# Spilling a score slot in two halves and adding adjacency quadrants one step later, in a graph network kernel on one Trainium2 core

## Chip, cores and metric

The kernel runs on one core of a Trainium2 chip. The metric is the device time of one execution in microseconds (us), as the median of several runs. A profiled execution gives the trace from which the rows below are taken.

## What is computed

The reference has 4096 nodes with 256 features and a dense 4096 x 4096 adjacency of zeros and ones. One layer of graph attention with 4 heads (64 features each) is applied twice with the same attention matrix, and is followed by three hops over the adjacency. Cut to what matters:

```
sig = sigmoid(f1[:, :, None] + f2[:, None, :])     # 4 heads x 4096 x 4096
att = softmax of sig over the neighbours, 0 elsewhere
Xa  = einsum('hij,hjd->hid', att, Xw)              # first application
...  batchnorm, MLP with elu, batchnorm
Y   = einsum('hij,hjd->hid', att, Yh)              # second application
...  elu, MLP, batchnorm, layernorm
out = x @ w[0];  p = x
for idx in 1, 2, 3:
    p = adj @ p;  out = out + p @ w[idx]           # hops
result = layernorm(x + out)
```

Both patterns of the layer are the adjacency itself, so one masked softmax serves for both.

## The kernel before

The program is written by hand, engine by engine: each engine has its own list of instructions, and semaphores order them. SyncE (SP) issues most DMAs, in the order in which they stand in its list; a wait in that list holds up everything behind it.

**The first application** is the first 970 us or so. It runs over 4 blocks (a half of the 4096 targets, 2048 of them, times a pair of heads; `b` = 0 to 3), each with 8 iterations `j` of 4 steps `t`, a step being a tile of 128 sources. A step works in its slot of `ring`, [128, 4 slots, 2 heads, 2048] f32. ScalarE (ACT, `scores`, line 884) writes tanh for head 0 and head 1 (line 905), and between the two the exp of the step before over both heads (line 882). VectorE (DVE, `mask_scores`, line 1150) multiplies each head by the mask of bytes `mask8` (line 1158), one instruction a head, each of which adds 1 to `masked[t]`. TensorE (PE, `step`, line 641) multiplies the slot into psA (line 654) and into the denominators (line 663), and sets `contracted[t]`.

The slots of odd steps (t = 1, 3) are also stored to DRAM, in `scores_scratch` (`spill`, line 363, 2 MB each), for the second application, which loads them back (line 485) instead of computing them anew. Before ACT writes an odd slot again it waits for `spilled[t]` and `contracted[t]` (lines 890 to 892). In block 0 SP runs `keep_bytes` (line 367), which also loads the f32 adjacency (line 336) and stores it as bytes (line 377); there a spill is issued in the step after its own. In blocks 1 to 3 it runs `read_masks` (line 425). In each step this waits until both heads are masked, loads the mask of the step two further on into the slot of `mask8` that has come free (`load_mask`, line 361), then, in odd steps, issues the spill (line 364). POOL converts the other half of the adjacency in blocks 1 and 2 (line 1722).

**The sums of adjacency quadrants.** The hops multiply with a scheme of 7 products for 8 quadrants and need five sums of quadrants of the byte adjacency. They are made in blocks 2 and 3, one unit an iteration, 16 units. SP's `sum_stage` (line 415) follows each step of `read_masks`: at t = 0 it stores the last two sums of the unit before and loads four quarters into `quarter_in` (line 406, 256 KB each), at t = 2 it stores the first three (line 413). DVE's `sum_quarters` (line 1261) follows the masks of the step: at t = 1 it waits for the quarters and makes three sums (lines 1271 to 1273), at t = 3 it makes the other two with two flips and two additions (lines 1277 to 1281). The fifth sum uses the buffer of the first, so DVE waits at t = 3 for the store of the first. In the first 8 steps of a block DVE has other work behind the masks too: it reads out the block before, inverts the denominators (line 1226), scales and takes statistics (the list `end_parts`).

In the profile's names adj8_scratch is adj_scratch, sums8 is sums, mask8 is mask, f1_rows is f_rows. A 2 MB spill is 128 rows of 16 KB.

Of the kernel before, what the change touches and what calls it, by code (L numbers as in the profile page):

```python
# [22 lines left out]
U8 = mybir.dt.uint8  # L23
I32 = mybir.dt.int32
ds = bass.ds

P = 128
# [6 lines left out]
SPAN = 2048  # L34
HALVES = N // SPAN
BLOCKS = HALVES * PAIRS
BANK = 512
STEPS = 4
ITERS = NT // STEPS
APP = BLOCKS * ITERS  # L40
# [4 lines left out]
START = 1  # L45
# [34 lines left out]
def gnn_kernel(nc, xT, adjT, head_w, head_wT, v12, params, enc_wT, dec_wT, hop_w, out):  # L80
# [5 lines left out]
    scores_dram = nc.dram_tensor("scores_scratch", [APP, 2, P, 2 * SPAN], F32, kind="Internal").ap()  # L86
# [48 lines left out]
    att = placer(region)  # L135
# [3 lines left out]
    ring = att("ring", [P, STEPS, 2, SPAN])  # L139
# [37 lines left out]
    spare = placer(mask_at)  # L177
    quarter_in = spare("quarter_in", [P, 4, STEPS * BANK], U8, 1)
    sums8 = [spare(f"sums8_{k}", [P, STEPS * BANK], U8, 1) for k in range(4)]
    sums8.append(sums8[0])  # L180
    prd = placer(early_hop)
    yT = prd("yT", [P, 2, PAIRS, CHUNK])
    products = [prd("products0", [P, CT, HOPS * F]), prd("products1", [P, CT, HOPS * F])]
# [2 lines left out]
    with ctx:  # L186
# [6 lines left out]
        def slots(name, n=2):  # L193
            return [sem(f"{name}{i}") for i in range(n)]
# [29 lines left out]
        masked = slots("masked", STEPS)  # L224
        lhs_ready = slots("lhs_ready", STEPS)
        contracted = slots("contracted", STEPS)
        spilled = slots("spilled", STEPS)
# [63 lines left out]
        sums_stored = [*adj8_out, last_stored]  # L291
        quarters_read, quarters_summed, flipped = adj_in[0], *adj8_ready[0:2]

        def sums_before(o):
            return 16 * ITERS + START if o < SUMS - 1 else 0
# [38 lines left out]
        def _(sp):  # L334
# [25 lines left out]
            def load_mask(at, t, slot):  # L360
                sp.dma_start(mask8[:, slot].rearrange("p (h x) -> p h x", h=QUARTERS), at).then_inc(mask_in[t], 16)

            def spill(it, t):
                sp.dma_start(scores_dram[ds(it, 1), t // 2].rearrange("a p x -> p (a x)"),
                             ring[:, t].rearrange("p h i -> p (h i)")).then_inc(spilled[t], 16)

            def keep_bytes(j):

# [27 lines left out]
                if last:  # L396
                    spill(j, STEPS - 1)
# [17 lines left out]
            def sum_stage(b, j, t):  # L415

                q = (b - PAIRS) * ITERS + j
                if t == 0:
                    if q:
                        store_sums(q - 1, (3, 4))  # L420
                    load_quarters(q)
                elif t == 2:
                    store_sums(q, (0, 2, 1))

            def read_masks(b, j, last):

                it = b * ITERS + j
                for t in range(STEPS):

                    ahead, then = t + 2 - STEPS * (t >= 2), j + (t >= 2)  # L430
                    half = b // PAIRS
                    if last and t >= 2:
                        half, then = (b + 1) // PAIRS, 0
                    sp.wait_ge(masked[t], 2 * it + 2)
                    if half < HALVES:
                        if half and isinstance(then, int) and then % 2 == 0 and ahead == 0:
                            sp.wait_ge(converted[then // 2], 16 * 2 * STEPS)
                        load_mask(adj8_step(half, then, ahead), ahead, t % 2)
                    if t % 2:
                        spill(it, t)  # L440
                    if b >= PAIRS:
                        sum_stage(b, j, t)

# [48 lines left out]
                             ).then_inc(inv_in, 16)  # L492

            for t in (1, 3):
                sp.wait_ge(spilled[t], 16 * APP + START)
                sp.wait_ge(masked[t], 2 * APP)
            for b in range(BLOCKS):
                second(b, 0)
# [362 lines left out]
        def _(act):  # L861
# [22 lines left out]
            def scores(a, b, j, t):  # L884


                q, it = b % PAIRS, b * ITERS + j
                use = a * APP + it

                act.wait_ge(contracted[t], use + START)  # L890
                if t % 2:
                    act.wait_ge(spilled[t], 16 * it + START)
                initial = a == 0 and b == 0
                if initial:
                    act.wait_ge(values_ready, max(1, j * STEPS + t - 2))
                for hh in range(2):
                    f1 = f1_rows[:, q, hh]
                    if initial and j == 0 and t == 0:
                        act.wait_ge(f1_wide, hh + 1)
                        f1 = (psA, psB)[hh][:, :]  # L900
                    elif initial and j == 0 and t == 1:
                        act.wait_ge(f1_copied, hh + 1)
                    elif isinstance(j, int) and not initial:
                        act.wait_ge(f1_in[hh], 16 * (a * BLOCKS + b))
                    act.activation(ring[:, t, hh], f1, ACT.Tanh,  # L905
                                   bias=f2_half[:, ds(j * STEPS + t, 1), 2 * q + hh], scale=0.5
                                   ).then_inc(tanh_done[t], 1)
                    if a == 0 and hh == 0 and (b or t or not isinstance(j, int) or j):

                        exps(use if t else use - 1, (t - 1) % STEPS)  # L910
                if a == 1:
                    for hh in range(2):
                        act.wait_ge(tanh_done[t], 2 * use + hh + 1)
                        act.activation(ring[:, t, hh], ring[:, t, hh], ACT.Exp, scale=0.5).then_inc(exp_done[t], 1)  # L914
# [67 lines left out]
                               ACT.Copy).then_inc(inv_copied, 1)  # L982
            act.wait_ge(weights_in, 3 * 16)
            act.wait_ge(coefficients_ready, 1)
            act.wait_ge(spilled[1], 16 * APP + START)
            mlp("enc", PARAMS.index("enc_mlp_b"))
            with act.Fori(0, CHUNKS // 2) as i:
                for c in range(2):
# [94 lines left out]
        def _(dve):  # L1083
# [16 lines left out]
            for hh in range(2):  # L1100
                a = slice(D * hh, D * (hh + 1))
# [3 lines left out]
            for h in range(H):  # L1105
                a = slice(D * (h % 2), D * (h % 2 + 1))
# [154 lines left out]
            def sum_quarters(q, t):  # L1261

                a11, a12, a21, a22 = [quarter_in[:, k].bitcast(I32) for k in range(4)]
                to = [tile[:].bitcast(I32) for tile in sums8]
                if t == 1:
                    dve.wait_ge(quarters_read, 16 * ITERS + 16 * 4 * (q + 1))
                    for o in range(3):
                        dve.wait_ge(sums_stored[o], sums_before(o) + 16 * q)
                    if q:
                        dve.wait_ge(sums_stored[4], sums_before(4) + 16 * q)  # L1270
                    dve.tensor_tensor(to[0], a21, a22, ALU.add).then_inc(quarters_summed, 1)
                    dve.tensor_tensor(to[2], a11, a22, ALU.add).then_inc(quarters_summed, 1)
                    dve.tensor_tensor(to[1], a11, a12, ALU.add).then_inc(quarters_summed, 1)
                elif t == 3:
                    dve.wait_ge(sums_stored[3], sums_before(3) + 16 * q)
                    dve.wait_ge(sums_stored[0], sums_before(0) + 16 * (q + 1))
                    dve.tensor_scalar(to[3], a22, ONE_OF_EACH, None, ALU.bitwise_xor)
                    dve.tensor_scalar(to[4], a11, ONE_OF_EACH, None, ALU.bitwise_xor).then_inc(flipped, 1)
                    dve.wait_ge(flipped, ITERS + q + 1)
                    dve.tensor_tensor(to[3], to[3], a12, ALU.add).then_inc(quarters_summed, 1)  # L1280
                    dve.tensor_tensor(to[4], to[4], a21, ALU.add).then_inc(quarters_summed, 1)
# [58 lines left out]
            q = b % PAIRS  # L1340
# [481 lines left out]
```

## Time and profile before

| | |
|---|---|
| time, median of 3 runs | 2337.45 us |
| lowest, highest | 2330.47, 2339.76 us |
| time of the profiled execution | 2335.38 us |
| its span, first to last instruction | 2333.6 us |
| mean granted clock of TensorE, share of full | 0.971 |
| PE busy | 2077.7 us (89%) |
| ACT busy | 2011.9 us (86%) |
| DVE busy | 1540.0 us (66%) |

The span has several stages with different limits, so the busy shares of the whole say little: the first application ends at about 970 us, the second at about 1530, and the hops fill the rest. The change lies in the first application alone. A table by stretches shows which engine is busy there.

### The profile page before, as it was taken

Reading aid. Unit: us, or ns where it says so; the run is one execution under the profiler, and the core shown is the slowest. Engines: PE = TensorE matmul, PEld = TensorE weight load, DVE = VectorE, ACT = ScalarE, POOL = GpSimd, SP = SyncE. Lnnn points to the kernel's source line nnn. Section 1 sums busy time; section 2 is a strip of 40 time slices with the busy share of each in tenths; the row PEclk is TensorE's granted clock in tenths of the full one; section 3 lists DMA queues with packets and bytes.
Section 4 is the critical chain, followed back from the end, with each engine's and each line's share of the span. In section 5 each row is a group of like instructions: output and inputs, shape, how many; then the busy total and the mean of one; then the engine's idle time right before and its main releaser. Section 6 shows DMA issues by size and latency. Waiting matters only on the chain.

```text
span 2333.6 us, 26347 instructions
## 1 busy us (share of the span) xinstructions
PE 2077.7 (89%) x9836; PEld 1030.0 (44%) x9836; DVE 1540.0 (66%) x1529; ACT 2011.9 (86%) x1103; POOL 101.0 (4%) x130
## 2 busy tenths in 40 slices
PE   6999887777878887789999999979999999999998
PEld 2333222222222222253333333334488888888886
DVE  6988866677778987786676767671245554544556
ACT  7999999999999999859999999944477767777777
POOL 0000010000000000000011110001100000000001
PEclk8999999999999999999999999989999999999999
DMA  7999899887768676628898988813355655464556
GB/s 261 356 344 333 265 208 223 202 271 252 266 261 315 254 267 261 253 88 321 329 356 328 352 330 310 333 50 127 122 176 144 185 158 146 146 205 140 145 172 192
DMA packets 211813, 551.25 MB, mean 236 GB/s; under 512 B 15728, under 2 KB 114416, under 8 KB 188816
## 3 DMA queue, kind: packets, MB, share of 16 engines
q1 hardware_dynamic: 181824, 494.01, 60.3%
q0 software_dynamic: 24192, 37.76, 8.2%
q10 hardware_dynamic: 5712, 18.35, 2.1%
q8 instruction: 53, 0.87, 0.2%
q14 instruction: 32, 0.26, 0.0%
HBM read 390.60 MB, written 193.00 MB: 250 GB/s over the span
## 4 chain that ended last, share of the span: by engine, by line
PE 42%; ACT 25%; issue 14%; DVE 11%; DMA 6%; SPq 1%; ACTq 0%; POOL 0%; DVEq 0%; POOLq 0%
PE psA L835 26%; ACT ring L905 12%; DVE ring L1158 8%; ACT ring L882 7%; ACT ring L914 5%; PE psA L654 5%; PE psB L791 5%; PE psB L663 2%; DMA quarter_in<-adj_scratch 2%; DMA scores_scratch<-ring 2%; PE psB L654 1%; PE psB L818 1%; PE psA L576 1%; DMA ring<-scores_scratch 1%; SPq L406 1%
## 5 line engine op out<-in xcount | busy, mean ns | idle before, releaser
L1158 DVE TENSOR_TENSOR ring<-ring,mask 128x2048 f32<-128x2048 f32 x384 | 862.3, 2286 | 302.0 <-ACT ring L914 148.8
L654 PE MATMUL psA<-ring,lhs 128*64 128x512 f32 x3072 | 725.6, 619 | 194.0 <-DVE ring L1158 176.0
L905 ACT ACTIVATE ring<-f_rows,f_half 128x2048 f32<-128x2048 f32 x382 | 743.1, 1989 | 19.2 <-DMA scores_scratch<-ring 8.6
L835 PE MATMUL psA<-adjr,right 128*128 128x512 f32 x2688 | 616.1, 390 | 1.8 <-issue 1.5
L1053 ACT ACTIVATE adjr<-adj 128x2048 fp32r<-128x2048 uint8 x252 | 465.7, 1911 | 152.6 <-PE psA L835 149.8
L835 PEld LDWEIGHTS psA<-adjr,right 128*128 128x128 f32 x2688 | 502.7, 188 | 106.4 <-issue 2.3
L654 PEld LDWEIGHTS psA<-ring,lhs 128*64 128x64 f32 x3072 | 237.9, 141 | 660.3 <-issue 594.6
L882 ACT ACTIVATE ring<-ring 128x4096 f32<-128x4096 f32 x128 | 461.1, 3602 | 0.0
L663 PE MATMUL psB<-ring,ones 128*32 128x512 f32 x2048 | 246.0, 598 | 0.0
L654 PE MATMUL psB<-ring,lhs 128*64 128x512 f32 x1024 | 228.0, 598 | 13.3 <-DVE ring L1158 10.4
L914 ACT ACTIVATE ring<-ring 128x2048 f32<-128x2048 f32 x128 | 236.5, 1896 | 0.0
L1563 DVE CAST adjr<-adj 128x2048 fp32r<-128x2048 uint8 x60 | 73.6, 1227 | 223.7 <-PE psA L835 195.8
L654 PEld LDWEIGHTS psB<-ring,lhs 128*64 128x64 f32 x1024 | 78.7, 137 | 162.6 <-issue 144.4
L663 PEld LDWEIGHTS psB<-ring,ones 128*32 128x32 f32 x2048 | 53.5, 109 | 181.6 <-issue 181.6
L791 PE MATMUL psB<-hopw,yT 128*128 128x512 f32 x256 | 112.3, 597 | 0.0
L1032 ACT ACTIVATE products<-psB,row_rstd 128x768 f32<-128x768 f32 x32 | 28.8, 900 | 69.7 <-PE psB L791 69.7
L1561 DVE TENSOR_SCALAR adjr<-adj 128x2048 fp32r<-128x2048 uint8 x24 | 29.4, 1227 | 87.6 <-PE psA L835 87.6
L1739 POOL DMA_DIRECT2D mask<-adj_scratch x64 | 48.7, 761 | 802.7 <-DVE ring L1158 415.9
L791 PEld LDWEIGHTS psB<-hopw,yT 128*128 128x128 f32 x256 | 48.6, 192 | 58.1 <-issue 58.1
L1166 DVE COPY lhs<-values 128x128 f32<-128x128 f32 (+1 forms) x256 | 50.7, 218 | 3.3 <-issue 2.4
L1722 POOL DMA_DIRECT2D adj_scratch<-in_adjT x32 | 23.6, 739 | 570.2 <-DVE ring L1158 570.2
L1489 DVE TENSOR_TENSOR yT<-yT,xTc 128x1024 f32<-128x1024 f32 x8 | 9.8, 1225 | 46.9 <-ACT yT L1020 46.8
(141 smaller groups left out, 1010.2 us busy)
## 6 DMA issues: line engine op xcount, KB each, us to landing
scores_scratch<-ring SPq DMA_DIRECT2D x64, 2048.0 KB, 8.4
ring<-scores_scratch SPq DMA_DIRECT2D x64, 2048.0 KB, 9.2
adj<-sums_scratch SPq DMA_DIRECT2D x240, 256.0 KB, 2.7
mask<-in_adjT SPq DMA_DIRECT2D x32, 1024.0 KB, 8.4
mask<-adj_scratch SPq DMA_DIRECT2D x96, 256.0 KB, 3.5
adj<-adj_scratch SPq DMA_DIRECT2D x96, 256.0 KB, 2.7
sums_scratch<-sums SPq DMA_DIRECT2D x80, 256.0 KB, 3.6
quarter_in<-adj_scratch SPq DMA_DIRECT2D x64, 256.0 KB, 4.9
```

Of the source, the lines that this page charges most:

```text
L654: mm = pe.matmul(acc[D * hh:D * hh + D, at], lhs[:, t, hh * D:(hh + 1) * D], ring[:, t, hh, at], start=first, stop=last, tile_position=(0, ...
L663: mm = pe.matmul(den[g:g + 32, k // 2 * BANK:(k // 2 + 1) * BANK], ones[:, 0:32], ring[:, t, hh, k * BANK:(k + 1) * BANK], start=first, st ...
L791: mm = pe.matmul(psB[:, at:at + BANK], yT[:, c, q, t * P:(t + 1) * P], hopw[:, q, half * BANK:(half + 1) * BANK], start=q == 0, stop=q == ...
L835: mm = pe.matmul(acc, w[:, g * STEPS + t, k], adjr[:, g, t], start=g + t + k == 0, stop=g == GROUPS - 1 and t == STEPS - 1 and k == 1)
L882: act.activation(both, both, ACT.Exp, scale=0.5).then_inc(exp_done[t], 1)
L905: act.activation(ring[:, t, hh], f1, ACT.Tanh, bias=f2_half[:, ds(j * STEPS + t, 1), 2 * q + hh], scale=0.5).then_inc(tanh_done[t], 1)
L914: act.activation(ring[:, t, hh], ring[:, t, hh], ACT.Exp, scale=0.5).then_inc(exp_done[t], 1)
L1053: act.activation(adjr[:, g].rearrange("p t x -> p (t x)"), adj8[g][:], ACT.Copy, bias=-1.0 if p in SHIFTED else 0.0).then_inc(cast_done[g], 1)
L1158: dve.tensor_tensor(ring[:, t, hh], ring[:, t, hh], m, ALU.mult).then_inc(masked[t], 1)
L1166: dve.tensor_copy(lhs[:, t:t + 1], values[:, ds(j * STEPS + t, 1), q * P:(q + 1) * P]).then_inc(lhs_ready[t], 1)
L1563: dve.tensor_copy(to, adj8[g][:]).then_inc(cast_done[g], 1)
L1739: pool.dma_start(mask8[:, t // 2].rearrange("p (h x) -> p h x", h=QUARTERS), at).then_inc(mask2_in[t // 2], 16)
```

## The change

Three edits. `spill` issues two DMAs, one for each head, and counts both, so all waits on `spilled` have twice the number. In blocks 1 to 3 SP waits in odd steps for the first head's mask, issues that half, then waits for the second, issues the mask load and the other half. In block 0 both halves are issued one after the other where the whole was. The three first sums are made at t = 2 instead of 1 and stored at t = 3 instead of 2. The fifth sum has a buffer `sums8_4` of its own behind `lhs`, so that the waits for the stores of sum 0 at t = 3 and of sum 4 at t = 1 are gone; DVE waits for the stores of sums 3 and 4 of the unit before at t = 3.

```diff
-    sums8.append(sums8[0])
+    sums8.append(att("sums8_4", [P, STEPS * BANK], U8, 1))
...
-            def spill(it, t):
-                sp.dma_start(scores_dram[ds(it, 1), t // 2].rearrange("a p x -> p (a x)"),
-                             ring[:, t].rearrange("p h i -> p (h i)")).then_inc(spilled[t], 16)
+            def spill(it, t, heads=(0, 1)):
+                for hh in heads:
+                    sp.dma_start(scores_dram[ds(it, 1), t // 2, :, hh * SPAN:(hh + 1) * SPAN].rearrange("a p x -> p (a x)"),
+                                 ring[:, t, hh]).then_inc(spilled[t], 16)
...
-                elif t == 2:
+                elif t == 3:
                     store_sums(q, (0, 2, 1))
...
+                    if t % 2:
+                        sp.wait_ge(masked[t], 2 * it + 1)
+                        spill(it, t, (0,))
                     sp.wait_ge(masked[t], 2 * it + 2)
                     if half < HALVES:
...
                     if t % 2:
-                        spill(it, t)
+                        spill(it, t, (1,))
...
-                    act.wait_ge(spilled[t], 16 * it + START)
+                    act.wait_ge(spilled[t], 2 * 16 * it + START)
...
-                if t == 1:
+                if t == 2:
                     dve.wait_ge(quarters_read, 16 * ITERS + 16 * 4 * (q + 1))
                     for o in range(3):
                         dve.wait_ge(sums_stored[o], sums_before(o) + 16 * q)
-                    if q:
-                        dve.wait_ge(sums_stored[4], sums_before(4) + 16 * q)
...
                 elif t == 3:
-                    dve.wait_ge(sums_stored[3], sums_before(3) + 16 * q)
-                    dve.wait_ge(sums_stored[0], sums_before(0) + 16 * (q + 1))
+                    for o in (3, 4):
+                        dve.wait_ge(sums_stored[o], sums_before(o) + 16 * q)
```

The order on DVE in an iteration of block 2, first as before, from the masks of step 1 to the first operation of step 3's sums. The semaphores adj8_out0 to 2 and last_stored count stores of sums, adj_in0 counts loaded quarters:

```order
L1158 TENSOR_TENSOR ring_76<-ring_76,mask8_80 128x2048 [waits exp_done1,mask_in1]
L1158 TENSOR_TENSOR ring_76<-ring_76,mask8_80 128x2048 [waits exp_done1]
L1271 ISA sums8_0_102<-quarter_in_101 128x1024 [waits adj8_out2,adj8_out1,last_stored,adj8_out0,adj_in0]
L1272 ISA sums8_2_104<-quarter_in_101 128x1024
L1273 ISA sums8_1_103<-quarter_in_101 128x1024
L1166 COPY lhs_81<-values_74 128x128 [waits contracted2]
L1158 TENSOR_TENSOR ring_76<-ring_76,mask8_80 128x2048 [waits exp_done2,mask_in2]
L1158 TENSOR_TENSOR ring_76<-ring_76,mask8_80 128x2048 [waits exp_done2]
L1166 COPY lhs_81<-values_74 128x128 [waits contracted3]
L1158 TENSOR_TENSOR ring_76<-ring_76,mask8_80 128x2048 [waits exp_done3,mask_in3]
L1158 TENSOR_TENSOR ring_76<-ring_76,mask8_80 128x2048 [waits exp_done3]
L1277 TENSOR_SCALAR sums8_3_105<-quarter_in_101 128x512 [waits adj8_out0,adj8_out3]
```

and the same piece now:

```order
L1162 TENSOR_TENSOR ring_76<-ring_76,mask8_80 128x2048 [waits exp_done1,mask_in1]
L1162 TENSOR_TENSOR ring_76<-ring_76,mask8_80 128x2048 [waits exp_done1]
L1170 COPY lhs_81<-values_74 128x128 [waits contracted2]
L1162 TENSOR_TENSOR ring_76<-ring_76,mask8_80 128x2048 [waits exp_done2,mask_in2]
L1162 TENSOR_TENSOR ring_76<-ring_76,mask8_80 128x2048 [waits exp_done2]
L1273 ISA sums8_0_102<-quarter_in_101 128x1024 [waits adj8_out1,adj8_out2,adj8_out0,adj_in0]
L1274 ISA sums8_2_104<-quarter_in_101 128x1024
L1275 ISA sums8_1_103<-quarter_in_101 128x1024
L1170 COPY lhs_81<-values_74 128x128 [waits contracted3]
L1162 TENSOR_TENSOR ring_76<-ring_76,mask8_80 128x2048 [waits exp_done3,mask_in3]
L1162 TENSOR_TENSOR ring_76<-ring_76,mask8_80 128x2048 [waits exp_done3]
L1279 TENSOR_SCALAR sums8_3_105<-quarter_in_101 128x512 [waits last_stored,adj8_out3]
```

The three sums and the wait for the quarters stand one step later, between the masks of steps 2 and 3.

On SP, an iteration of block 2 from the quarter loads on, before (adj8_ready0 counts finished sums):

```order
L406 DMA quarter_in<-adj_scratch 128x2048 x4
L361 DMA mask_80<-adj_scratch 128x4x512 [waits masked1]
L364 DMA scores_scratch<-ring 128x4096
L361 DMA mask_80<-adj_scratch 128x4x512 [waits masked2]
L413 DMA sums_scratch<-sums_0_102 128x2048 [waits adj8_ready0]
L413 DMA sums_scratch<-sums_2_104 128x2048 [waits adj8_ready0]
L413 DMA sums_scratch<-sums_1_103 128x2048 [waits adj8_ready0]
L361 DMA mask_80<-adj_scratch 128x4x512 [waits masked3]
L364 DMA scores_scratch<-ring 128x4096
```

and now:

```order
L407 DMA quarter_in<-adj_scratch 128x2048 x4
L365 DMA scores_scratch<-ring 128x2048 [waits masked1]
L361 DMA mask_80<-adj_scratch 128x4x512 [waits masked1]
L365 DMA scores_scratch<-ring 128x2048
L361 DMA mask_80<-adj_scratch 128x4x512 [waits masked2]
L365 DMA scores_scratch<-ring 128x2048 [waits masked3]
L361 DMA mask_80<-adj_scratch 128x4x512 [waits masked3]
L365 DMA scores_scratch<-ring 128x2048
L414 DMA sums_scratch<-sums_0_102 128x2048 [waits adj8_ready0]
L414 DMA sums_scratch<-sums_2_104 128x2048 [waits adj8_ready0]
L414 DMA sums_scratch<-sums_1_103 128x2048 [waits adj8_ready0]
```

The mask load of an odd step stands between the two halves of the spill, and the three stores behind the spill of step 3. The order of PE, ACT and POOL is as before.

## Rows read from the trace of the kernel before

**Rows 1.** Table by stretches: blocks 0, 1, 2 and 3 of the first application.

```profile
core 0: us, PE busy (x) PEld busy (x) DVE busy (x) ACT busy (x) POOL busy (x), PEclk, DMA share, GB/s
35.00:271.00 236.00, 209.31 (x1170) 72.69 (x1168) 202.16 (x193) 235.87 (x98) 1.01 (x2) 0.99 0.95 332
271.00:513.00 242.00, 192.53 (x1058) 55.77 (x1056) 168.11 (x110) 237.15 (x98) 20.41 (x28) 0.96 0.91 226
513.00:740.00 227.00, 181.24 (x988) 52.56 (x988) 179.54 (x155) 219.96 (x92) 2.21 (x3) 0.94 0.73 261
740.00:960.00 220.00, 176.33 (x972) 51.22 (x968) 181.53 (x154) 218.70 (x90) 0.00 (x0) 0.95 0.72 272
```

**Rows 2.** Costliest groups: busy us, mean ns, idle before and its releaser.

```profile
L1158 DVE TENSOR_TENSOR ring<-ring,mask 128x2048 f32<-128x2048 f32 x384 | 862.3, 2286 | 302.0 <-ACT ring L914 148.8
...
L905 ACT ACTIVATE ring<-f_rows,f_half 128x2048 f32<-128x2048 f32 x382 | 743.1, 1989 | 19.2 <-DMA scores_scratch<-ring 8.6
...
L882 ACT ACTIVATE ring<-ring 128x4096 f32<-128x4096 f32 x128 | 461.1, 3602 | 0.0
```

**Rows 3.** Waits of ACT: 265 to 500 us, then 500 to 970; total, times, longest.

```profile
ACT ring L905 <- DMA scores_scratch<-ring: 3.3, 3, 1.8
...
ACT ring L905 <- DMA scores_scratch<-ring: 5.2, 5, 2.3
ACT ring L905 <- PE psB L663: 2.7, 2, 1.8
ACT ring L905 <- issue: 1.9, 2, 1.5
```

**Rows 4.** Timeline of block 2: start, length, instruction, idle before and its releaser.

```profile
529.87 3.59 ACT L882 ACTIVATE ring<-ring 128x4096 f32<-128x4096 f32 x1
...
535.34 4.49 DVE L1158 TENSOR_TENSOR ring<-ring,mask 128x2048 f32<-128x2048 f32 x2
...
536.55 3.50 SPq L406 DMA_DIRECT2D quarter_in<-adj_scratch  x4
540.09 0.52 SPq L361 DMA_DIRECT2D mask<-adj_scratch  x1
540.65 0.72 SPq L364 DMA_DIRECT2D scores_scratch<-ring  x1
...
546.76 0.69 DVE L1271 CUSTOM_DVE_ANT_0 sums<-quarter_in 128x1024 uint16<-128x1024 uint16 x1 [4.73 <-DMA quarter_in<-adj_scratch]
...
552.53 2.00 ACT L905 ACTIVATE ring<-f_rows,f_half 128x2048 f32<-128x2048 f32 x1 [2.30 <-DMA scores_scratch<-ring]
...
569.13 2.01 ACT L905 ACTIVATE ring<-f_rows,f_half 128x2048 f32<-128x2048 f32 x1 [0.90 <-DMA scores_scratch<-ring]
...
584.77 2.00 ACT L905 ACTIVATE ring<-f_rows,f_half 128x2048 f32<-128x2048 f32 x1 [0.95 <-DMA scores_scratch<-ring]
```

**Rows 5.** Line 364, the 2 MB spills: block 0 (16), then block 1 (17).

```profile
DMA to landing us min/median/max: 7.6/8.5/11.4
...
DMA to landing us min/median/max: 7.4/10.3/12.9
```

**Rows 6.** Transfers of 1 MB: line 875 (f1_rows, 14), then line 336 (adjacency, 32).

```profile
DMA to landing us min/median/max: 4.6/8.0/20.0
...
DMA to landing us min/median/max: 5.1/8.4/11.8
```

**Rows 7.** Waits of DVE, 500 to 970 us: total, times, longest.

```profile
DVE sums L1271 <- DMA quarter_in<-adj_scratch: 35.9, 15, 7.8
```

**Rows 8.** Line 406, the quarter loads of block 3 (32).

```profile
DMA to landing us min/median/max: 4.1/4.6/6.2
```

**Rows 9.** Line 361, the mask loads of block 1 (33).

```profile
DMA to landing us min/median/max: 3.0/4.7/9.7
```

**Rows 10.** Timeline of DVE at the end of the first application.

```profile
964.27 4.49 DVE L1158 TENSOR_TENSOR ring<-ring,mask 128x2048 f32<-128x2048 f32 x2
...
971.66 1.23 DVE L1342 TENSOR_SCALAR inv_den<-psB 128x1024 f32<-128x1024 f32 x1 [0.90 <-PE psB L663]
```

More of the change, by code:

```diff
@@ L494, in _ @@
             for t in (1, 3):
-                sp.wait_ge(spilled[t], 16 * APP + START)
+                sp.wait_ge(spilled[t], 2 * 16 * APP + START)
                 sp.wait_ge(masked[t], 2 * APP)
@@ L984, in _ @@
             act.wait_ge(coefficients_ready, 1)
-            act.wait_ge(spilled[1], 16 * APP + START)
+            act.wait_ge(spilled[1], 2 * 16 * APP + START)
             mlp("enc", PARAMS.index("enc_mlp_b"))
```

## The prediction, made before the changed kernel was run

> **What bounds the kernel now.** I read the table by stretches first [rows 1]. Its columns to look at are ACT's busy time against the length of the stretch. In block 0 of the first application ACT works 235.87 of 236 us, in block 1 237.15 of 242, in block 2 219.96 of 227, in block 3 218.70 of 220. So ACT sets the time of these 970 us, and all that it is ever idle there is 0.13 + 4.85 + 7.04 + 1.30 = 13.3 us. The groups of instructions [rows 2] give its work, two lines of ACT: each step has two tanh of 1.99 us and an exp of 3.60 us, overlapped at their ends to 7.3 us a step; the 32 steps of a block take 32 x 7.3 = 233 us. Nothing in the change touches that work. What it can take away is the idle time, and this is the first fact: **the cap is some 13 us, 0.57% of 2333.6.**
>
> ACT's waits [rows 3] split the 13.3 us. Block 1 has 3.3 us in three waits for the store of a ring slot to DRAM (the spill). Blocks 2 and 3 have 5.2 us in five such waits, 2.7 us in two waits for PE, and 1.9 us in two that the view puts to no one. Those two stand at the start of a block, where ACT writes an odd slot again, so I count them as spills as well. In all about 10.4 us are spills and 2.7 us PE. All of it goes through to the end: the second application and the hops start from where the first ends.
>
> **How late a spill may be.** In the piece of the timeline [rows 4], exp of a step in slot 1 ends at 533.46, DVE masks it from 535.34 to 539.83, SP issues the mask load at 540.09 and the spill at 540.65, and ACT stands still for 2.30 us until 552.53, when the slot is free. ACT wanted the slot at 552.53 - 2.30 = 550.23, which is 16.8 us after the end of its exp. Of these the two masks take 4.5 and SP up to 0.8 to get to the spill. So a landing of some 11.5 us is the most that is hidden, if DVE starts at once; each us that DVE is behind comes off (here 1.9). The landings are 7.6 at least, 8.5 in the middle and 11.4 at most in block 0, and 7.4, 10.3 and 12.9 in block 1 [rows 5], which is why block 0 just doesn't wait and block 1 sometimes does.
>
> **Part one, the spill in halves.** Removed: 64 issues of 2 MB. Added: 128 issues of 1 MB, 64 more. SP spends 0.5 to 0.7 us on an issue [rows 4], 32 to 45 us more in all over 970; SP's issues of a step sum to some 4 us of 7.3 even where they are longest (3.50 + 0.52 from 536.55 on), so no cost. In block 0 both halves go out together, so nothing is gained there. In blocks 1 to 3 head 0 leaves after the first mask, that is 2.29 us earlier (the line of DVE in [rows 2]); head 1 leaves where the whole did. What does a half take? No 1 MB store of the ring is in the trace. The nearest rows are 1 MB transfers with rows of 8 KB, the same as a half has: at least 4.6 us for f1_rows and 5.1 us for the adjacency tiles [rows 6], against 7.4 at least for 2 MB [rows 5]. If head 0 is through by then, head 1 lands 7.4 - 5.1 = 2.3 to 7.4 - 4.6 = 2.8 us sooner, less some 0.3 for the second issue; that can't exceed the head start, so 2.0 to 2.3. The other bound is nothing gained or a small loss: the DMA share is 0.91 in block 1 [rows 1], and where the engines are busy with something else all the while, an early start brings no byte forward. I take 2.0, since shares of 0.91, 0.73 and 0.72 [rows 1] leave gaps between the transfers and the halves fill them.
>
> The ten spill waits are at most 1.8 us in block 1, 2.3 and 1.5 in the others [rows 3], and 0.90 and 0.95 are two more of them [rows 4]. A credit of 2.0 clears all but one. That one is the 2.30: there SP spends 3.50 us on the four quarter loads, to 540.05 [rows 4], and head 0 is masked at 535.34 + 2.29 = 537.63. So head 0 can leave only at 540.05, 0.6 us ahead of the old spill and behind 1 MB of quarters. I keep 1.8 of it, and 0.5 of the 1.5, where 2 MB of f1_rows are in flight. Removed: 10.4 - 1.8 - 0.5 - 0.3 for block 1 = 7.8 us.
>
> A rule speaks against this part. The Trainium skill, page "DMA: Bandwidth & Descriptors", section "Anatomy of one DMA — SWDGE (gpsimd) path", fits a DMA as about 2.0 us plus its bytes over 436 GB/s. By that a spill would go from 6.8 to 8.8 us if the two fixed parts followed each other, which would eat the head start, and the result would be that of (a) below. The rows decide otherwise for me: four quarter loads are issued in 3.5 us at most [rows 4] and each lands after 4.6 us in the middle [rows 8], so the last is down about 8 us after the first was issued, where four in series would need 18. Transfers of one queue overlap.
>
> **What queues behind the early half.** In odd steps the mask load of the step two further on now stands behind 1 MB. Its landing is 3.0 / 4.7 / 9.7 us in block 1 [rows 9]; the odd ones pay up to 2.8 us more (the 1 MB of above). DVE wants it two steps after, 14.6 - 4.5 = 10.1 us after the issue. The long ones are those of even steps, behind the previous spill, which now lands sooner. Cost nothing; if this cover goes, DVE starts its mask by that much later, and slack of the spill goes with it.
>
> **Part two, the sums one step later.** DVE waits 35.9 us in 15 waits for the quarters, the longest 7.8 [rows 7]. They are issued in step 0 and were used after the mask of step 1; now after the mask of step 2, 7.3 us later. That is nearly as much as the longest wait, and most are under 5: they go to 0. DVE isn't the bound, so this pays only through lateness: after such a wait the masks of steps 2 and 3 are late, PE is late, and ACT waits 2.7 us for PE [rows 3]. That goes in full, 2.7. The work of DVE is the same, 7 operations a unit. The spill of step 3 now has the three sums, 3 x 0.69 = 2.1 us (the first at 546.76 in [rows 4]), in front of its mask, where before they lay in front of step 2. At the start of a block, where DVE is behind for evacuation and reciprocal, the sum of the work ahead of step 3 is unchanged. The buffer of its own for the fifth sum takes away the wait for the store of the first; no view shows time there, so nothing. SP's three stores of sums move behind the spill of step 3; who waits for them is DVE three steps later. At the tail [rows 10] the last mask starts at 964.27 and PE's denominators release DVE at 971.66 after 0.90 idle. The three sums now stand ahead of the last mask: the mask before it isn't late any more, but 2.1 us of sums follow it, so the last starts up to some 0.8 later (an estimate); PE has work until then. I book +0.2.
>
> **Sum.** 7.8 + 2.7 - 0.2 = 10.3, less 0.3 for block 0, where a landing of 11.4 is just below the 11.5 and two issues take 0.3 longer than one: **10 us**. The profiled execution took 2335.38, span 2333.6; it becomes 2325.4. The median shown is 2337.45, 2.1 above that execution, and I take the same 10 off it: 2327.4.
>
> **The rivals.**
> (a) Only the lateness of DVE goes, and the halves bring nothing, because the DMA engines serve other transfers in those 2.3 us, or SP holds head 0 up as at 540. For: 0.91 in block 1, and spills that land after 12.9. Against: 0.73 in blocks 2 and 3. Then go the 2.7 of PE and the 0.90 and 0.95 [rows 4] that follow a late DVE: 4.5 us, 2332.9.
> (b) All 13.1 go (the sum of [rows 3]): 2324.3. For: each wait but one is under 2.0. Against: the case at 540.
> (c) Slower: DMA becomes the bound of block 0. An iteration there moves 4 MB of spills, 4 MB of adjacency, 1 MB of bytes and 0.5 MB of columns in 29.2 us; the row shows 332 GB/s at a share of 0.95 [rows 1]. If the share means what it says, only 5% are free. The spill is 42% of the bytes; if rows of 8 KB instead of 16 KB cost q more engine time, an iteration needs 0.42q more. It decides from q = 12%: below, it is hidden. At q = 25% it is 10.5% - 5% = 5.5% of 236 us and some 3% of block 1, 13 + 7 = 20 us. With the gain of 2.7 only, the time is 2355. Against: the 1 MB rows of 8 KB [rows 6] show no such price.
> (d) The change doesn't do what it says: the store of head 0 never leaves before head 1, for SP is late at every odd step. SP has issued its four loads before head 0 is masked in the ordinary step, so only with (a)'s number, 2333.
>
> **How the numbers follow.** Forecast 0.52, (a) 0.27, (b) 0.11, (c) 0.07, (d) 0.03. The median of this kernel can be told from no change at about 0.5%, 11.7 us, so below 2325.8 is faster. My likeliest case is 1.6 us short of that, and the three runs shown spread over 9 us. I give faster three quarters of (b), four tenths of the forecast, and a bit of (a): 0.31. Slower takes (c) and a little of the spread: 0.08. Same 0.61. The range reaches down past (b), to 2320 with the spread of the medians, and up past (a) to 2340, where (c) is left out.
>
> **What would show it.** In the profile after: ACT idle in blocks 1 to 3 near 3 us instead of 13; no wait of DVE for quarters; no wait of ACT for PE in block 2; head 0 issued 2.3 us before head 1, and head 1 landing after 5 to 7 us; block 0 as long as before. Wrong would be: ACT waits in block 0, a DMA share there at 1.0 with landings over 11.5, or DVE waiting for masks.

## The result, and the profile after

The changed kernel takes 2324.84 us in the median of 8 runs (2322.89 to 2327.58), the kernel before 2338.26 in the 8 runs beside it. The ratio is 0.9953, with a 95% interval from 0.9941 to 0.9964. The medians lie 13.4 us apart; the ratio makes it 11.0 us (8.4 to 13.8), and the profiled executions 11.5. Forecast were 10, and the time lies inside the range. Below, a gain is given both ways where they differ. Run twice more on other occasions, the same kernel came out at 0.9955 and 0.9953. The profiled execution went from 2335.38 to 2323.85 us, its span from 2333.6 to 2322.2.

The table by stretches, after, over the same four stretches as [rows 1] (ACT busy is the fourth pair of numbers, at the end stand the granted clock, the DMA share and GB/s):

```profile
35.00:271.00 236.00, 209.21 (x1176) 72.58 (x1172) 202.31 (x193) 235.84 (x97) 1.66 (x2) 0.99 0.96 335
271.00:513.00 242.00, 189.89 (x1082) 55.82 (x1076) 172.67 (x112) 240.94 (x100) 19.77 (x27) 0.99 0.94 227
513.00:740.00 227.00, 174.75 (x980) 51.94 (x978) 184.97 (x160) 224.16 (x94) 2.21 (x3) 0.98 0.77 271
740.00:960.00 220.00, 173.83 (x1006) 51.21 (x1004) 181.58 (x156) 219.97 (x91) 0.96 (x2) 1.00 0.73 268
```

ACT is now idle for 0.16 + 1.06 + 2.84 + 0.03 = 4.1 us of these stretches, where it was 13.3. Its waits after, from 265 to 500 us and then from 490 to 960, against [rows 3] (total, times, longest):

```profile
ACT ring L909 <- issue: 0.2, 1, 0.2
...
ACT ring L909 <- DMA scores_scratch<-ring: 2.0, 1, 2.0
ACT ring L909 <- issue: 1.7, 2, 0.9
```

That is 3.9 us, against 13.1. No line is left with a wait for PE, and DVE has none for quarters, which were 2.7 and 35.9 us [rows 3, 7]. DVE waits once for a mask, 0.29 us. The one long wait left is in block 2, behind the four quarter loads (timeline after, SP, ACT and DVE):

```profile
529.68 4.49 DVE L1162 TENSOR_TENSOR ring<-ring,mask 128x2048 f32<-128x2048 f32 x2
529.94 3.61 SPq L407 DMA_DIRECT2D quarter_in<-adj_scratch  x4
...
533.60 0.74 SPq L365 DMA_DIRECT2D scores_scratch<-ring  x1
...
534.38 0.55 SPq L361 DMA_DIRECT2D mask<-adj_scratch  x1
534.98 0.96 SPq L365 DMA_DIRECT2D scores_scratch<-ring  x1
...
544.33 4.49 DVE L1162 TENSOR_TENSOR ring<-ring,mask 128x2048 f32<-128x2048 f32 x2 [0.29 <-DMA mask<-adj_scratch]
...
546.93 2.00 ACT L909 ACTIVATE ring<-f_rows,f_half 128x2048 f32<-128x2048 f32 x1 [2.03 <-DMA scores_scratch<-ring]
```

Head 0 was masked at 529.68 + 2.29 = 531.97, but SP was still issuing quarter loads until 533.55, so head 0 left only 1.4 us before head 1 (533.60 against 534.98). Elsewhere it leaves well ahead, here in block 1 at 283.03, 2.8 us before head 1 (timeline after, SP):

```profile
283.03 0.34 SPq L365 DMA_DIRECT2D scores_scratch<-ring  x1
285.23 0.40 SPq L361 DMA_DIRECT2D mask<-adj_scratch  x1
285.82 0.43 SPq L365 DMA_DIRECT2D scores_scratch<-ring  x1
```

From issue to landing the halves take 5.5 us in the middle in block 1, where the whole took 10.3, and 6.1 and 5.7 us in blocks 2 and 3; in block 0 the longest is 10.9, where it was 11.4.

Where the 11.4 us of span come from, by three marks in both traces: the first tanh (14.55 before, 13.70 after), the start of the MLP on ACT (987.09, 976.90) and the first tanh behind the MLP stages (1052.32, 1041.12). Up to the first mark 0.85, which is no effect of the change (it lay between 13.6 and 17.4 us in the profiles of this study, whatever the kernel). Between the first and the second 972.54 - 963.20 = 9.3, nearly the 9.2 us of waits. Between the second and the third 65.23 - 64.22 = 1.0, no effect of the change either: the changed kernel's other profiles have 64.1 and 65.8 there. The remaining 0.2 lies in all the rest.

### The profile page after: what moved, and what is told of

It is laid out like the page before. It is cut to its first block, busy times and chain, and to the rows that moved or that the text cites. A ratio compares the mean times of both kernels' runs of the same rounds, so it can differ in the third digit from the quotient of the medians.

```text
span 2322.2 us, 26446 instructions
## 1 busy us (share of the span) xinstructions
PE 2057.8 (89%) x9836; PEld 1026.9 (44%) x9836; DVE 1540.8 (66%) x1529; ACT 2010.9 (87%) x1103; POOL 101.0 (4%) x130
## 3 DMA queue, kind: packets, MB, share of 16 engines
q1 hardware_dynamic: 191040, 494.01, 61.4%
## 4 chain that ended last, share of the span: by engine, by line
PE 39%; ACT 29%; issue 14%; DVE 10%; DMA 7%; ACTq 0%; SPq 0%; POOL 0%; DVEq 0%; POOLq 0%
PE psA L839 26%; ACT ring L909 13%; ACT ring L886 10%; DVE ring L1162 7%; DMA scores_scratch<-ring 5%; ACT ring L918 5%; PE psB L795 5%; PE psA L658 3%; PE psB L667 2%; PE psB L658 1%; PE psB L822 1%; PE psA L580 1%; DMA ring<-scores_scratch 1%; DMA mask<-adj_scratch 0%; DVE hT L1206 0%
## 5 line engine op out<-in xcount | busy, mean ns | idle before, releaser
L658 PE MATMUL psA<-ring,lhs 128*64 128x512 f32 x3072 | 706.5, 605 | 201.5 <-DVE ring L1162 183.5
L658 PE MATMUL psB<-ring,lhs 128*64 128x512 f32 x1024 | 226.9, 595 | 13.3 <-DVE ring L1162 10.9
```

The costliest lines, as they stand in the source:

```text
L658: mm = pe.matmul(acc[D * hh:D * hh + D, at], lhs[:, t, hh * D:(hh + 1) * D], ring[:, t, hh, at], start=first, stop=last, tile_position=(0, ...
```

## The experiments

Two theories were tried. The prediction's: the halves clear most spill waits (7.8 us), the sums clear the waits for PE (2.7). The rival: what counts is how late DVE is, and the halves bring little. All ratios are to the kernel before on the same chip, with their 95% intervals. The waits of ACT are sums over blocks 1 to 3.

**The halves alone** (`halves_only`): the kernel before with both edits of `spill` and the early issue, none on the sums.

```diff
+                    if t % 2:
+                        sp.wait_ge(masked[t], 2 * it + 1)
+                        spill(it, t, (0,))
                     sp.wait_ge(masked[t], 2 * it + 2)
...
-                        spill(it, t)
+                        spill(it, t, (1,))
```

> The spill in two halves with head 0 early, the sums of quadrants as before. Main theory (halves land some 2 us sooner, which clears most of the spill waits): ACT idle in blocks 1 to 3 falls from 13.1 us to 5 or 6 (the 2.7 us for PE and the 2.3 us at the quarter loads stay), DVE still waits some 36 us for quarters, time 7 us under the kernel before, ratio 0.997. Rival (only the lateness of DVE counts, halves bring nothing): ACT idle stays at 11 to 13 us, ratio 1.000.

Measured: 0.9988 (0.9979 to 0.9996), medians 2331.80 against 2335.93: 4.1 us by the medians, 2.8 by the ratio. That is less than the prediction's theory had. ACT's waits from 490 to 960 us:

```profile
ACT ring L909 <- PE psB L667: 4.3, 4, 1.6
ACT ring L909 <- issue: 2.5, 2, 1.7
ACT ring L909 <- DMA scores_scratch<-ring: 2.2, 2, 1.1
```

They sum to 9.0, against 9.8 before. The spill waits fell, from 5.2 to 2.2, but the waits for PE rose from 2.7 to 4.3. The two kinds stand at different slots. First the kernel before, then the halves alone, in block 2 (timeline, ACT):

```profile
552.53 2.00 ACT L905 ACTIVATE ring<-f_rows,f_half 128x2048 f32<-128x2048 f32 x1 [2.30 <-DMA scores_scratch<-ring]
...
560.82 2.01 ACT L905 ACTIVATE ring<-f_rows,f_half 128x2048 f32<-128x2048 f32 x1 [0.88 <-PE psB L663]
```

```profile
546.75 2.00 ACT L909 ACTIVATE ring<-f_rows,f_half 128x2048 f32<-128x2048 f32 x1 [1.11 <-DMA scores_scratch<-ring]
...
555.72 2.01 ACT L909 ACTIVATE ring<-f_rows,f_half 128x2048 f32<-128x2048 f32 x1 [1.56 <-PE psB L667]
```

The wait for PE comes one step of 7.3 us after the wait for the spill, at the next slot, an even one that is not stored at all. There the matrix products are late, because DVE had waited for quarters and masked late (one such chain is shown at the end of the document). Single waits vary from execution to execution, but the sums agree. The four profiles with the old sums and no head start (the two of the kernel before, `halves_late`, `buffer_only`) each have two waits for PE in blocks 2 and 3, 2.3 to 3.3 us together. With the halves alone there are four, and the spill waits are 2.2 us instead of 4.4 to 5.2. So what the halves take away at odd slots comes back for the most part at even ones, which ACT reaches sooner. Block 1, where no sums are made, fell to 0.2. So in the profile the halves pay in block 1 alone.

**The sums alone** (`sums_only`, and once more as `sums_again`): the edits of the sums, stores and buffer, with the whole spill.

```diff
-    sums8.append(sums8[0])
+    sums8.append(att("sums8_4", [P, STEPS * BANK], U8, 1))
...
-                elif t == 2:
+                elif t == 3:
                     store_sums(q, (0, 2, 1))
...
-                if t == 1:
+                if t == 2:
                     dve.wait_ge(quarters_read, 16 * ITERS + 16 * 4 * (q + 1))
```

> The sums one step later with a buffer for the fifth, the spill whole as before. Main theory: ACT's waits for PE (2.7 us) and the two spill waits behind a late DVE (0.90 and 0.95) go, DVE no longer waits for quarters, ACT idle 8 to 9 us, time 4 to 5 us under the kernel before, ratio 0.998. Rival (the sums carry nearly all of the gain of 11 to 13): ACT idle under 5 us, ratio 0.995.

> The sums alone once more. Its first profile had 0.7 us of spill waits in block 1, where the kernel before had 3.3 with the same instructions. If block 1's waits differ from execution to execution, this profile shows another number between 0 and 4 there; if something in the change causes them, 0.7 again.

Measured: 0.9970 (0.9958 to 0.9981) and 0.9972 (0.9963 to 0.9981), medians 2326.84 against 2335.93 and 2329.41 against 2335.95: 9.1 and 6.5 us by the medians, 7.0 and 6.5 by the ratios. Waits 3.7 and 5.1 us. The second profile, 490 to 960 us:

```profile
ACT ring L905 <- DMA scores_scratch<-ring: 2.3, 3, 1.2
ACT ring L905 <- issue: 1.2, 2, 0.6
```

Blocks 2 and 3 fell from 9.8 to 3.5 us (3.0 in the first profile) without any spill cut in two. The rival was right there. The two waits for PE and the 0.90 and 0.95 of [rows 4], 4.6 us together, are gone to the last. The wait of 2.30, which the prediction had put on SP's quarter loads, is best taken with the one two steps ahead of it (0.19): in the three profiles with the old sums and whole spills the two make 2.5, 2.7 and 2.3 us, with the sums moved 1.2 and 2.0. So DVE's lateness was a part of it, not all.

**The kernel before, profiled again** (`before_again`).

> The kernel before, one look: a second profile of the same program. If block 1's spill waits vary between executions: not 3.3 again but anything from 0 to 4. Blocks 2 and 3 repeat at 8 to 11 us, since the wait for quarters makes them in every execution.

Block 1 (265 to 490 us) shows

```profile
ACT ring L905 <- DMA scores_scratch<-ring: 1.9, 2, 1.7
```

where the first profile had 3.3. With whole spills block 1 gave 3.3, 1.9, 1.4, 0.7, 1.6 and 1.5 us in six profiles of this study (four of them with the sums moved or a buffer more, which block 1 doesn't use), with halves issued early 0.2 to 0.8 in six. So the size of block 1's waits differs from execution to execution, and the early halves take nearly all of it. Blocks 2 and 3 repeated at 9.1.

**Both halves late** (`halves_late`): two DMAs, both in the place of the whole.

```diff
-            def spill(it, t):
-                sp.dma_start(scores_dram[ds(it, 1), t // 2].rearrange("a p x -> p (a x)"),
-                             ring[:, t].rearrange("p h i -> p (h i)")).then_inc(spilled[t], 16)
+            def spill(it, t, heads=(0, 1)):
+                for hh in heads:
+                    sp.dma_start(scores_dram[ds(it, 1), t // 2, :, hh * SPAN:(hh + 1) * SPAN].rearrange("a p x -> p (a x)"),
+                                 ring[:, t, hh]).then_inc(spilled[t], 16)
```

> Two DMAs of 1 MB, both issued after the second mask where the whole was; sums as before. Main theory (what helps is the early start of head 0, not the size): ACT idle 13 to 14 us as before, ratio 1.000. Rival (smaller transfers land sooner by themselves): ACT idle under 10, ratio 0.998. Rival (fixed cost of each DMA adds up): landing of the second half over 9.5 us in the middle of block 2, ACT idle over 20 us, ratio 1.005 or more.

Measured: 1.0014 (1.0004 to 1.0024), waits 12.6 us, as the prediction's theory said. The gain of the halves is the head start of head 0, and it is 1.0014 against 0.9988 that shows it. Two transfers instead of one cost 1.4 us of time by the medians, 3.3 by the ratio, over 64 spills. Landings from 490 to 730 us were 5.1 / 7.2 / 11.7 us here (least, middle, longest), against a median of 8.0 for the whole, so no second fixed cost shows in them.

**Shorter rows** (`rows_2k`): the scratch laid out in rows of 2 KB for store and load, one DMA each.

```diff
-    scores_dram = nc.dram_tensor("scores_scratch", [APP, 2, P, 2 * SPAN], F32, kind="Internal").ap()
+    scores_dram = nc.dram_tensor("scores_scratch", [APP, 2, PIECES, P, 2 * SPAN // PIECES], F32, kind="Internal").ap()
```

> One DMA per spill as before, but the scratch is laid out so that its rows in DRAM are 2 KB instead of 16 KB, for the store and for the load back; nothing else changed. It asks what shorter rows cost, eight times as many. Main theory (rows of 8 KB cost nothing and the bound is far): block 0 unchanged at 0.1 us of ACT idle, DMA share up by no more than 0.03, time within 10 us. Rival (block 0 has no room and shorter rows cost engine time): ACT waits for spills in block 0 by 10 us or more, landings of 12 us and over there, time up by 20 us or more.

Measured: 1.0103 (1.0088 to 1.0117), 2359.01 us. What was expected of block 0 held, the bound of 10 us on the time did not. Landings of the 35 to 265 us stretch, and ACT's waits from 265 to 500:

```profile
DMA to landing us min/median/max: 8.4/8.7/12.8
```

```profile
ACT ring L906 <- DMA scores_scratch<-ring: 12.3, 11, 1.8
ACT ring L906 <- issue: 1.5, 1, 1.5
```

Block 0 shows no wait from 24 to 265 us, though the longest landing rose from 11.4 to 12.8; from 265 to 500 us ACT waits 13.8 us where it was 3.3. The MLP starts 13.7 us later, counted from the first tanh, and behind it another 10.6 us are lost (2357.2 - 1000.11 against 2333.6 - 987.09), where the second application loads the short rows back. So rows of 2 KB do cost, and where it shows first is not block 0, at a DMA share of 0.95, but block 1 at 0.91. From 265 to 490 us the landings went from 7.4 / 10.3 / 12.1 to 8.0 / 12.8 / 13.4, and by the prediction's working some 11.5 is the most that is hidden.

**The changed kernel beside the sums alone** (`after_again`).

> The changed kernel once more, beside the sums alone on one chip, to price the halves on top of the sums. Theory A (what is left of the waits decides): the sums alone leave 3.7 us of ACT waits, the change left 3.9, so the two are equal within 1 us, ratio to the kernel before 0.996 for both. Theory B (the halves bring 4 us whatever else is done, as they did alone): the changed kernel is 4 us faster than the sums alone.

Measured: 0.9955 (0.9941 to 0.9968), 2324.56 us, against 2329.41 for the sums alone: 4.9 us less by the medians, 4.0 by the ratios. By time theory B holds, by the profiles theory A: the waits are 4.5 and 5.1 us, and from the first tanh to the MLP it is 963.6 and 964.1 us. The profile of the sums alone was its fastest run, 2325.01 of a spread up to 2333.10; the changed kernel's five runs here spread from 2322.76 to 2325.47, all of its nineteen from 2322.76 to 2327.60. Block 1's waits, which vary with the execution and which the halves remove, fit both, but there is no profile of one of the longer runs of the sums alone, so this is argued and not shown. In block 2 the halves bring nothing on top of the sums that the profiles show: the two waits that make 1.2 and 2.0 us with the sums alone make 2.0, 1.7 and 1.3 in the changed kernel.

**Splitting the quarter loads** (`quarters_split`): the changed kernel, loads 2 and 3 one step later.

```diff
-                    load_quarters(q)
+                    load_quarters(q, (0, 1))
+                elif t == 1:
+                    load_quarters(q, (2, 3))
```

> The changed kernel, with two of the four quarter loads issued a step later, behind the second half of the spill. The 2.0 us that the changed kernel still waits in block 2 for a spill stands behind four quarter loads that take SP 3.6 us to issue. If those loads are the cause: that wait falls under 1 us, ACT idle in blocks 1 to 3 from 3.9 to 2 or 3, 1 us faster than the changed kernel (not to be told apart by time). If the DMA engines are simply full there: the wait stays at 2. If the later loads come too late, DVE waits for quarters again, 5 us or more in all.

Measured: 0.9972 (0.9962 to 0.9982), 3.8 us slower than the changed kernel. The third case happened, and worse than named: the late loads, behind the half spill, made DVE wait again,

```profile
DVE sums L1275 <- DMA quarter_in<-adj_scratch: 24.7, 12, 6.8
```

and ACT's waits rose to 7.4 us, 2.4 of them for PE. Yet ACT no longer waits where the changed kernel has its 2.03. Its first wait behind the start of the block comes two steps later:

```profile
561.22 2.01 ACT L911 ACTIVATE ring<-f_rows,f_half 128x2048 f32<-128x2048 f32 x1 [1.43 <-DMA scores_scratch<-ring]
```

That speaks for the loads ahead of head 0 as the cause of the 2.03.

**The buffer alone** (`buffer_only`): `sums8_4` and its waits, the steps as before.

> The kernel before with nothing but the buffer of its own for the fifth sum and the waits that this takes away. Expected by the profile before, which shows no wait for a store of sums: no change, ratio 1.000, ACT waits 10 to 14 us. Rival: the buffer is what the sums' gain came from, ratio 0.997.

Measured: 1.0005 (0.9995 to 1.0015), waits 9.4 us. By itself the buffer brings nothing, as expected.

**The move without the buffer** (`moved_shared`): the two lines `t == 1` to `t == 2` and `t == 2` to `t == 3`, the fifth sum still in the first's buffer.

> The kernel before with the sums moved one step later and the fifth sum still in the buffer of the first. The store of the first sum is then issued only after the masks of step 3, and DVE waits for its landing (3.6 us in the middle, some 5 with the spill ahead of it in the queue) right there, 16 times: 60 to 100 us of DVE waits. Theory (DVE's lateness is what costs ACT): ACT waits over 15 us, ratio 1.002 or more: the move is worth nothing without the buffer. Rival (the wait for quarters was special): ratio 0.998.

Measured: 1.0381 (1.0363 to 1.0398), 2425.75 us, 90 us slower. The waits from 500 to 1040 us, then one of them in the timeline:

```profile
DVE sums L1277 <- DMA sums_scratch<-sums: 138.1, 15, 13.6
...
ACT ring L905 <- PE psB L663: 79.4, 14, 11.2
```

```profile
634.28 2.95 SPq L413 DMA_DIRECT2D sums_scratch<-sums  x3
...
642.08 0.43 DVE L1277 TENSOR_SCALAR sums<-quarter_in 128x512 int32<-128x512 int32 x1 [8.80 <-DMA sums_scratch<-sums]
```

The store of the first sum is issued behind the 2 MB spill of step 3, and DVE stands 8.80 us for it, where some 5 us a time had been expected. Beside DVE's 138.1 us of waits ACT has 79.4 us of waits for PE. So the stalls of DVE go to ACT by way of PE, and the buffer, worth nothing alone, is what makes the move pay.

**Quarter loads behind the spill** (`loads_in_step1`, with `after_third`, the changed kernel once more): loads at the end of step 1, first sums at step 3, the other two at step 0 of the next iteration.

```diff
-                if t == 0:
-                    if q:
-                        store_sums(q - 1, (3, 4))
-                    load_quarters(q)
-                elif t == 3:
-                    store_sums(q, (0, 2, 1))
+                if t == 0 and q:
+                    store_sums(q - 1, (0, 2, 1))
+                elif t == 1:
+                    if q:
+                        store_sums(q - 1, (3, 4))
+                    load_quarters(q)
...
+                if t == 3 and q < SUM_UNITS - 1:
+                    plain_sums(q)
+                elif t == 0 and q:
+                    flipped_sums(q - 1)
```

> A version meant to take what the change left. The changed kernel, with the quarter loads issued at the end of step 1, behind the second half of the spill, instead of in step 0 ahead of the first half; the first three sums are made at step 3, the other two at step 0 of the next iteration, the last unit's in the MLP stage where DVE stands idle. If the loads ahead of head 0 cause the 2.0 us left in block 2: it goes, DVE waits for no quarters (14.6 us to land), ACT waits in blocks 1 to 3 fall from 3.9 or 4.5 to 2 to 3, and 2 to 3 us are gained on the changed kernel, ratio to the kernel before 0.994 to 0.995. If the DMA engines are full there whatever the order: no gain, 0.9955.

> The changed kernel beside these on one chip, to compare loads_in_step1 with it: 0.9955 of the kernel before, ACT waits 3.9 to 4.5 us.

Measured: 0.9945 (0.9932 to 0.9959), 2323.02 us, against 0.9953 (0.9940 to 0.9966), 2324.89 us for the changed kernel. ACT's waits from 265 to 960 us are down to

```profile
ACT ring L909 <- issue: 1.8, 3, 0.9
```

against 3.0 in the changed kernel's third profile (1.3 for the spill in block 2). The wait behind the quarter loads is gone, so DMA engines that are full whatever the order were not its cause. With `quarters_split` this points to the loads' place ahead of head 0. Whether it is SP's time to issue them or their 1 MB in front in the queue was not told apart, and the sums were moved here too. Its median is the lowest measured here, and the interval lies clear of 1; the 1.9 us on the changed kernel lie inside the intervals.

## Why the prediction was right in its sum and wrong in its terms

- **ACT sets the time and its idle time is the cap: right.** 9.3 of the 11.4 us of span fall between the first tanh and the MLP, where ACT's waits fell by 9.2.
- **The halves, 7.8 us: mis-sized.** Alone they brought 4.1 us of time by the medians, 2.8 by the ratio. In the profile they removed the waits of block 1 (1.4 to 3.3 us where the sums were not moved, down to 0.2) and left those of blocks 2 and 3 at 9.0. The step that failed is the credit of 2.0 us against each spill wait, taken as if the waits were independent. In blocks 2 and 3 a late DVE makes waits for PE one slot behind those for spills: the spill waits fell by 3.0 us, while those for PE rose by 1.6 and those at the starts of the blocks by 0.6.
- **The sums, 2.7 us: mis-sized the other way.** Alone they brought 9.1 and 6.5 us by the medians, 7.0 and 6.5 by the ratios. Booked were only the waits whose releaser was PE, plus in (a) the 0.90 and 0.95. Of the 7.1 us that had been put down to the spill in blocks 2 and 3, the sums alone took away 4.1 and 3.6, since DVE's lateness stood behind them as well; and the 4.5 us of rival (a) were too few.
- **The sum of 10 us** was near the 11.0 measured because one term had some 4 to 5 us too much and the other some 4 us or more too little. Nothing but the cap of 13.3 us held the sum in place, so that the two errors cancelled is luck.
- **What remains: near in size.** Kept were 1.8 us at the quarter loads, 0.5 at the start of block 2 and 0.3 in block 1. The three profiles of the changed kernel show 2.0, 1.7 and 1.3, then 0.9, 1.5 and 1.1, then 0.2, 0.4 and 0.2. The start of block 3, which had been let go, keeps 0.8 in the first. But the 1.8 was reasoned as what a short head start leaves of 2.30, and with whole spills the sums alone leave only 0.23 and 1.17 at that slot.
- **SP's load, "some 4 us of 7.3": misread.** The two stores of sums of the same step were left out (timeline before, SP):

```profile
534.19 0.38 SPq L361 DMA_DIRECT2D mask<-adj_scratch  x1
534.62 1.89 SPq L413 DMA_DIRECT2D sums_scratch<-sums  x2
536.55 3.50 SPq L406 DMA_DIRECT2D quarter_in<-adj_scratch  x4
```

  That is 5.8 us of issues one after the other, and in the changed kernel such a row of issues keeps SP from sending head 0 in time.
- **Rival (c), a DMA bound in block 0:** no wait appeared there, with halves or with rows of 2 KB. The DMA engines' busy share for SP's queue was 60.3% of the span in both profiles of the kernel before (1407 and 1408 us, on average over the engines), and 61.4%, 60.9% and 60.9% in the changed kernel's three (1426, 1415 and 1414 us). The spills are 134 of its 494 MB, or 382 us of that by bytes (an estimate), so by the same estimate rows of 8 KB cost 2% to 5% more, under the 12% from which it would have counted.
- **The rule on fixed cost.** The Trainium skill, page "DMA: Bandwidth & Descriptors", section "Anatomy of one DMA — SWDGE (gpsimd) path", fits a DMA of GpSimd as about 2.0 us plus its bytes over 436 GB/s. The spills here are issued by SP, and two of 1 MB issued one after the other did not pay a second fixed part: with both halves late the landings were 7.2 us in the middle, against 8.0 for the whole, and the ratio was 1.0014. The measurement decides, as the quarter loads had shown.
- **The mask load behind the early half** made DVE wait once, for 0.29 us, and from 265 to 500 us not at all. The tail, +0.2 forecast, can't be seen: from the last tanh of the first application to the MLP it is 15.9 and 16.7 us in the two profiles of the kernel before, and 15.9 to 17.0 in the changed kernel's three.

## What to carry to other kernels

When several waits of the bounding engine come from the lateness of one other engine, price that lateness before the single waits: here, to shorten some of them brought the bounding engine sooner to the next. The releaser that the profile names at one wait does not say what stands behind it. Here a transfer cut in two paid by what it started earlier, not by its size, so look what stands ahead of it in the issuing engine's list. A buffer that shows no wait can still be what allows a consumer to be moved.

## What was not expected of the hardware

A long stall of DVE cost more than its length, since PE ran slower behind it. Before the change, DVE waited 7.82 us for quarters, PE stood idle for 7.94 us behind the late mask and then ran a step at a granted clock of 0.57, near its lower level of 1.2 GHz (timeline of the three engines, then that stretch of the table, where the granted clock is the third number from the end):

```profile
553.34 5.45 PE L654 MATMUL psA<-ring,lhs 128*64 128x512 f32 x16 [7.85 <-DVE ring L1158]
...
575.72 1.92 PE L663 MATMUL psB<-ring,ones 128*32 128x512 f32 x16
...
579.00 0.69 DVE L1271 CUSTOM_DVE_ANT_0 sums<-quarter_in 128x1024 uint16<-128x1024 uint16 x1 [7.82 <-DMA quarter_in<-adj_scratch]
...
580.95 4.49 DVE L1158 TENSOR_TENSOR ring<-ring,mask 128x2048 f32<-128x2048 f32 x2
...
585.58 6.39 PE L654 MATMUL psA<-ring,lhs 128*64 128x512 f32 x16 [7.94 <-DVE ring L1158]
...
591.90 1.92 PE L663 MATMUL psB<-ring,ones 128*32 128x512 f32 x16
...
593.76 3.65 PE L654 MATMUL psA<-ring,lhs 128*64 128x512 f32 x16
594.00 2.01 ACT L905 ACTIVATE ring<-f_rows,f_half 128x2048 f32<-128x2048 f32 x1 [1.84 <-PE psB L663]
```

```profile
585.58:591.97 6.39, 6.39 (x20) 1.94 (x24) 6.36 (x7) 6.39 (x3) 0.00 (x0) 0.57 0.54 187
```

The sixteen products took 6.39 us instead of 3.65, so PE was 2.7 us later than the stall itself made it. ACT's wait at the end of this chain is 1.84 us: by these rows (an estimate) it would not have waited here had the products run at the full clock. The same holds for the other wait for PE in block 2, 0.88 us at 560.82, behind products that took 5.45 us after 7.85 us of idle time. After the change the granted clock of the stretch from 513 to 740 us is 0.98 instead of 0.94 [rows 1], and PE's longest wait for a mask from 265 to 965 us is 2.4 us instead of 7.9.
